# ScalarE issues the transposing transfer of the rows, and the fifth chunk is loaded ahead of the first maxima

## The diff under test

ScalarE issues the transposing transfer of chunk c + 3 itself, behind its 7th exponential (k = 6) of the second half of chunk c, where SyncE issued it at the end of its round c. The transfer of chunk 2 stays on SyncE ahead of the loop. The load of the fifth chunk moves ahead of the first bounce of the maxima. The waits, the transfers and their sizes are the same.

```diff
+    def transpose_x(queue, n):
+        queue.wait_ge(x_split, n + 1)
+
+        queue.wait_ge(q_psum, DT * (n - 1))
+        queue.dma_start(xt[:, n % 2].rearrange("q i t k n -> q (i t k) n"),
+                     x16[:].rearrange("q i t d -> q (i t d)"), transpose=True).then_inc(xt_landed, 16)
...
-            def transpose_x(n):
-                sp.wait_ge(x_split, n + 1)
-
-                sp.wait_ge(q_psum, DT * (n - 1))
-                sp.dma_start(xt[:, n % 2].rearrange("q i t k n -> q (i t k) n"),
-                             x16[:].rearrange("q i t d -> q (i t d)"), transpose=True).then_inc(xt_landed, 16)
...
             load_x(3)
-            transpose_x(2)
+            transpose_x(sp, 2)
+            load_x(4)
             bounce_max(0, 0)
             bounce_q(1, 0)
             stack_max(0, 0)
...
             bounce_max(0, 1)
             stack_q(1, 1)
-            load_x(4)
             stack_max(0, 1)
             load_x(5)
...
                 if c + 2 < CHUNKS:
                     bounce_q(c + 2, 1)
-                if c + 3 < PREPARED:
-                    transpose_x(c + 3)
...
                         exp_step(half, k)
+                        if t == 1 and k == 6 and c + 3 < PREPARED:
+                            transpose_x(act, c + 3)
                         if k == 5 and c + 2 < CHUNKS:
                             q_copy(c + 2, t)
```

## The program it belongs to

```python
x = x + tanh(g_xattn) * attention(layernorm(x), ctx, mask)
x = x + tanh(g_ffn) * ffn(layernorm(x))

# attention: q = q_input @ W_Q + b_Q; k, v from ctx; 16 heads
sim = einsum('bhqd,bhkd->bhqk', q, k) / sqrt(16)
sim = where(mask, neg_inf, sim)
out = einsum('bhqk,bhkd->bhqd', softmax(sim), v) @ W_O + b_O
# ffn
h = silu(x @ wg.T) * (x @ wu.T)
y = h @ wd.T
```

## Baseline

| | before |
|---|---|
| median of 3 runs | 398.02 us |
| the profiled execution: time, span | 397.47 us, 395.5 us |
| PE busy | 332.6 us (84%) |
| VectorE (DVE) busy | 266.4 us (67%) |
| ScalarE (ACT) busy | 182.0 us (46%) |
| GpSimd (POOL) busy | 177.4 us (45%) |
| feed-forward begins on PE (L1512) | 262.2 us |
| load of the fifth chunk issued | 54.21 us |
| transposing transfer of one chunk issued by SyncE | 103.68 us, for 2.89 us |
| PE waits for the turned values (`tp`) ahead of L912 | 3.3 us, 6 times |

### Its profile

One profiled execution on the slowest core, in us unless ns is written; L12 is line 12 of the kernel. 1 busy time (PEld: TensorE's weight loads), 2 busy tenths in 40 slices (PEclk: granted clock), 3 DMA queues, 4 the chain that ended last, 5 costly groups with the idle time before them and its releaser, 6 DMA issues. The chain is left out here.

```text
span 395.5 us, 6516 instructions
## 1 busy us (share of the span) xinstructions
PE 332.6 (84%) x2406; PEld 158.1 (40%) x2406; DVE 266.4 (67%) x511; ACT 182.0 (46%) x352; POOL 177.4 (45%) x153
## 2 busy tenths in 40 slices
PE   0977418869799897996998899889999999999983
PEld 0544102312333332432333233344655655656652
DVE  3966727958778586585476665349888797884661
ACT  1343015645666565464464565135444344353430
POOL 6289551745887575764646434204413323120000
PEclk9998756968999898696697888899999999999998
DMA  7568571372543455245344300001140440531111
GB/s 214 148 188 197 140 190 45 81 163 83 113 122 96 103 153 119 59 133 106 87 122 89 56 2 0 2 0 30 27 108 11 96 107 0 108 80 28 54 55 56
DMA packets 60642, 35.32 MB, mean 89 GB/s; under 512 B 35832, under 2 KB 59816, under 8 KB 60608
## 3 DMA queue, kind: packets, MB, share of 16 engines
q1 hardware_dynamic: 59840, 34.46, 35.0%
q0 software_dynamic: 208, 0.15, 0.5%
q10 hardware_dynamic: 560, 0.26, 0.2%
HBM read 15.85 MB, written 11.60 MB: 69 GB/s over the span
## 5 line engine op out<-in xcount | busy, mean ns | idle before, releaser
L805 DVE TENSOR_REDUCE neg_max<-mx 128x4 f32<-128x616 f32 x128 | 97.3, 791 | 54.6 <-PE mx L922 54.3
L624 ACT ACTIVATE probs<-st_bank 128x512 f32<-128x512 f32 x160 | 89.7, 595 | 68.6 <-PE st_bank L966 65.8
L922 PE MATMUL mx<-k_stack,q_stack 49*128 49x154 f16 x512 | 46.3, 252 | 22.1 <-DVE neg_max L805 14.0
L1485 DVE SCALAR_TENSOR_TENSOR n_hidden<-n_up_bank,n_silu 128x512 f32<-128x512 f32 x48 | 32.6, 681 | 28.8 <-PE n_up_bank L1512 25.2
L1436 ACT ACTIVATE n_silu<-n_gate_bank 128x512 f32<-128x512 f32 x48 | 28.0, 595 | 51.7 <-PE n_gate_bank L1512 51.7
L1512 PE MATMUL n_gate_bank<-xt,w_gu 128*128 128x512 f16 x192 | 49.3, 379 | 1.8 <-PEq L335 1.8
L1512 PE MATMUL n_up_bank<-xt,w_gu 128*128 128x512 f16 x192 | 49.3, 379 | 0.0
L922 PEld LDWEIGHTS mx<-k_stack,q_stack 49*128 49x128 f16 x512 | 20.9, 99 | 68.5 <-issue 34.2
L997 PE MATMUL acc<-wo,att_t 128*128 128x256 f32 x112 | 43.7, 509 | 0.0
L546 POOL TENSOR_TENSOR att<-tp,inv 128x512 f32<-128x512 f32 x16 | 16.9, 1056 | 55.4 <-DVE inv L823 55.4
L966 PE MATMUL st_bank<-q_stack,k_stack 50*128 50x512 f16 x128 | 38.3, 427 | 3.1 <-ACT probs L624 2.7
(11 more groups left out here) (131 smaller groups left out, 444.1 us busy)
## 6 DMA issues: line engine op xcount, KB each, us to landing
q_stack<-q_scratch SPq DMA_DIRECT2D x32, 192.0 KB, 3.4
x_sb<-in_x_dram SPq DMA_DIRECT2D x8, 512.0 KB, 5.1
q_scratch<-q_hi SPq DMA_DIRECT2D x32, 128.0 KB
out_dram<-x_sb SPq DMA_DIRECT2D x7, 512.0 KB, 3.3
q_scratch<-q_lo SPq DMA_DIRECT2D x16, 128.0 KB
k_stack<-k_scratch SPq DMA_DIRECT2D x4, 240.0 KB, 4.6
wi_gu<-in_w_gate_t_dram SPq DMA_DIRECT2D x1, 768.0 KB, 4.6
wi_gu<-in_w_up_t_dram SPq DMA_DIRECT2D x1, 768.0 KB, 4.6
```

The lines of the kernel that those rows point to most:

```text
L624: act.activation(probs[:, k, :], st_bank[k % 2][:, :], ACT.Exp, scale=EXP_SCALE).then_inc(exp_done, 1)
L805: dve.tensor_reduce(neg_max[:, t, :, UNIT_PAIRS * w:UNIT_PAIRS * (w + 1), tile], mx[v % 2][:, :, 0:UNIT_PAIRS * KEYS].rearrange("q r (a k) ...
L922: return pe.matmul(mx[v % 2][:, r, KEYS * a:KEYS * a + KEYS], q_stack[rows, n % 2, p, P * tile:P * tile + P], k_stack[rows, p, n // PER_BA ...
L1485: dve.scalar_tensor_tensor(hidden[:, h % 2, :], up_bank[use % FFN_BANKS][:, :], HIDDEN_SCALE * WEIGHT_SCALE / X_SCALE, silu[:, use % FFN_B ...
```

## Timing with the edit

Change in run time: -6.9%.

| | before | after |
|---|---|---|
| median | 398.06 us (396.86 to 399.12, 4 runs) | 374.44 us (368.86 to 381.09, 4 runs) |
| ratio, 95% interval | | 0.9311 (0.9224 to 0.9397) |
| span of the profiled execution | 395.5 us | 370.3 us |
| mean granted clock over the span | 0.898 | 0.945 |
| PE busy | 332.6 us | 321.0 us |

The kernel is 6.9% faster; the ratio leaves out the two of the four executions after the change that count as slow (376.57 and 381.09 us), while the medians are over all four and differ by 23.6 us, 5.9%. Of the 25.2 us that the span is shorter, 25.0 lie ahead of the feed-forward, which takes the same time as before (133.3 and 133.1 us to the end). PE has the same 2406 matmuls and is busy 11.6 us less: a first sign that it is the clock, and not only waits, that changed.

The account below looks back on a forecast made before the run. No engine is full in attention; PE's fixed order and whatever it waits for last set the time, and the feed-forward only shifts. Sum: 398.0 - 5.5 (opening) - 10 (transposed rows) + 9 (issue on ScalarE) = 391.5 us, range 386.5 to 398.

Parts of the forecast that it names:

- both waits that the prediction named: Attention stage: PE's 6.67 us behind VectorE in the opening, and its 12.7 us for transposed rows in five first halves.
- Step 1, the opening: Opening of attention: the fifth chunk's load, issued some 13 us earlier, lands before it is needed; gain about 5.5 us.
- The guess of 1 us for the crossing: Opening: the early load shares DMA engines with the first bounces of queries and maxima; 1 us taken off the gain.
- Step 2, the wait for the transposed rows: Five first halves: transfer issued about 4 us earlier lands in time; 12.7 - 5 x 0.55, gain about 10 us.
- Step 3, the issue on ScalarE: Second halves: 1.8 to 2.9 us of issue delays ScalarE's later work; seven chunks lose 5 to 12.6 us, 9 taken.
- the slack that the prediction itself had read: Second half from 93.7: ScalarE idles 0.75 us before the projection copy, PE only 0.30 us beside it.
- The rival: Issue holds ScalarE 4 us or more, seven second halves lose about 3 us each, opening gains 3; 406 us; slower: 0.10.

## Looking back

### Why the prediction was wrong

The predicted time was 391.5 us (386.5 to 398); measured were 374.44 us, 23.6 us less than before instead of 6.5. The direction held, and so did both waits that the prediction named as the source of the gain. Two of its three sizes did not: the price of the wait for the transposed rows, in which the clock was left out, and the cost of the issue on ScalarE.

**The main cause of the measured outcome.** In the first half of chunks 1 to 5, PE waited 2.0 to 3.5 us for the transposed rows, 12.7 us in all, and behind four of these five waits TensorE's granted clock stood at its lower level: in one half the 9.75 us of unbroken matmuls after the wait ran at 0.50. The five halves took 75.69 us before and 51.58 us after, 24.1 us less, of which about 9.9 us are waits and 14.4 us are the same matmuls at the higher clock. Two runs show that this is the cause. With the transfer left late on SyncE and seven throwaway matmuls run by PE while it waits, the kernel took 376.5 us, where it took 390.9 us without them, with the clock at 1.00 in all five halves; the late transfer's dearer part is the clock. And with SyncE issuing the transfer one step earlier in its round, and nothing moved to ScalarE, it took 367.5 us (ratio 0.9297, 0.9186 to 0.9408), no slower than the changed kernel (0.9311): it is the time at which the transfer is issued, not the engine that issues it, that brings the gain. The counter-test agrees: issued by ScalarE but behind its tenth exponential, it took 387.9 us, with 8.5 us of waits and a clock of 0.69 to 0.88 in the first halves.

**Step 1, the opening: right.** 5.5 us were predicted for loading the fifth chunk before VectorE needs it: the 6.7 us that PE waited, less 1 for the crossing of this load with the transfers of queries and maxima through DRAM. The two traces differ by 5.7 us at the first `v_rest` matmul of the second half of chunk 0, and with the load alone moved the kernel took 390.9 us, 7 us less than before (ratio 0.9861, 0.973 to 0.9993). The guess of 1 us for the crossing was, if anything, too dear. Taken from the first transfer of the maxima to DRAM, the stretch to that matmul was 26.9 us before the change, 20.0 in the changed kernel and 20.0 to 20.6 in the four others with the early load, 6.3 to 6.9 us less, so that about all of the 6.7 us came back. With the issue alone moved, its load late, this stretch took 29.1 us, so it spreads by some 2 us for other reasons. That the changed kernel's profile shows only 5.7 is due to a later start: this first transfer came at 44.18 us in it, and at 41.85 us with the issue on ScalarE behind the tenth exponential, a kernel whose program is the same up to there.

**Step 2, the wait for the transposed rows: the mechanism right, the term mis-sized.** This is the step that failed. The sum took the 12.7 us of wait less the wait that replaces it, 10 us, and set the slower matmuls behind the wait at nothing. The idle time came out as forecast, 9.9 us; the whole term measured 24.1 us, since the slower matmuls were worth another 14.4 us. The rows of before held what was missing. The two matmuls behind the wait of 3.47 us took 1.04 us and those in an undisturbed half 0.59 us; the halves with a wait were 12.0 to 18.7 us long, those without 10.5 us (chunk 0's, 9.1), up to 8.2 us more where the wait was 2.0 to 3.5. The length of the stretch, not the length of the wait, was the price to read. The Trainium skill (TensorE: Matmul & The Clock Gate, section "HAM oscillation — how this bites in real kernels") describes a wait on a DMA behind which the next stretch of matmuls starts at the lower clock, and counts that loss apart from the wait. This trace agrees, with 0.50 over 9.75 us behind a wait of 2.04 us; the waits in the page's example are longer, and here 2 us was enough.

**Step 3, the issue on ScalarE: too dear, 9 us predicted, 4.9 measured.** The prediction took the issue as work in series behind the 7th exponential, with the 8th pushed back by all of it. The trace shows it beginning at 111.64, 0.27 us before the 7th exponential itself begins and while a copy of the queries runs; of its 1.69 us, about 1.0 lie beside work of ScalarE that is still under way, and 0.7 are lost. The 0.75 us that ScalarE idled ahead of the copy of the projection take them up. With this 1.0 us of overlap, and with the slack that the prediction itself had read (0.75 us on ScalarE and 0.30 on PE), issues of 2.23, 2.71 and 3.23 us should cost an estimated 0.2, 0.7 and 1.2 us; they cost 0.1, 0.6 and 1.1, and the two of 1.7 and 1.8 us cost nothing. So the slack was right, and the overlap was missing. The sixth half, that of chunk 0, had an issue of 2.64 us and cost 3.1: PE waited 1.4 us for an exponential, and the granted clock was 0.50 from 73.8 to 77.3 us, so that PE was busy 1.6 us longer than before. With SyncE issuing the transfer early, the six halves took 61.8 us, as before the change, against 66.7. Why some issues take 3.2 us and others 1.7 was not settled; with the issue alone moved, too, the two longest (3.37 and 3.91 us) came in the same two halves, those of chunks 3 and 4.

**The rival.** The strongest way to a slower kernel was an issue that holds ScalarE for 4 us or more. The longest was 3.23 us, and the median 2.23 us; with the issue alone moved, one lasted 3.91 us. A loss of 3 us, which it forecast for each second half, was seen in one of them, and there half of it was clock.

**What stays open.** Whether the transfer is better issued by ScalarE at all: with SyncE issuing it early the median was 367.5 us and the changed kernel's 374.4 us, but they were not timed side by side, and their ratios to the kernel before have overlapping intervals. The two profiles differ by 9.7 us up to the feed-forward. Of these, 4.9 us are the second halves without ScalarE's issue and 1.7 us the opening, against which the first halves take 1.4 us more; 4.5 us lie behind the second half of chunk 5, where PE's waits are the same (5.1 us with SyncE, 5.0 in the changed kernel) and only the clock is higher, and they need not come back in another execution. The Trainium skill (DMA: Bandwidth & Descriptors, section "Issuing engines are not separate DMA queues") says that transfers started by different engines run on the same DMA engines, and that a second issuer saves only the time of issuing; the runs agree as far as they go, since the second issuer brought nothing that an earlier place on SyncE did not.

### What to carry to other kernels

When PE waits in the middle of a dense stretch, compare the whole stretch with an undisturbed one, its PE busy time and its granted clock too: here 9.9 us of waits came with 14.4 us of slower matmuls. A transfer that is late by 2 us is mended by its place in the order of issue; which engine issues it is a second question, to be tested apart. In this kernel an issue between activations cost what was left of it beyond the activations already under way, less the idle time ahead of the next instruction on which another engine waited; read both from the trace before pricing it.

### What the runs showed of the hardware that was not expected

- A wait of about 2 us was enough to be followed by the lower clock, though not always: of three waits of 1.97 to 2.04 us before the change, the halves around them show 1.00 (2.01 us), 0.87 (1.97 us) and 0.69 (2.04 us). In the kernel with only the load moved, a wait of 2.01 us in the same half that had shown 1.00 gave 0.87. With the issue late on ScalarE, halves with waits of 1.24 to 1.84 us show 0.69 to 0.88.
- The time of equal kernels goes with the mean granted clock: the kernel before took 392.42 us at 0.914, 394.05 at 0.906 and 396.80 at 0.894. That it is the short waits of such halves that decide it is inferred from the profiles, since the other executions carry only the mean.
- The lower clock lasted long once it had come, with PE busy without a gap: 9.75 us and 12.05 us in two halves before the change, 3.1 us in another.
- Seven matmuls of 128x512 without use, in each of five halves, made the kernel 14 us faster (390.9 to 376.5 us).
- The transposing transfer held SyncE for 2.9 us in the median directly behind the bounces of the queries, and 1.9 us one step earlier.
